# Adding the products of two neighbouring states on GpSimd before TensorE sums them

### What is the reference?

```python
def step(h, inp):
    d_t, B_t, C_t, x_t = inp
    dA = jnp.exp(d_t[..., None] * A)
    h = dA * h + (d_t * x_t)[..., None] * B_t[:, None, :]
    y = jnp.einsum('ben,bn->be', h, C_t)      # 16 states n, 256 channels e
    return (h, y)
_, ys = jax.lax.scan(step, h0, xs)
y = ys.transpose(1, 0, 2) + D_skip * xi
y = y * jax.nn.silu(z)
return y @ out_proj_w
```

### Which lines change?

GpSimd still multiplies each state by its row of C. After the second state of a pair it also adds the two products in place, and TensorE adds only the sum: its first half of the channels in the odd unit after the pair, its second half in the next odd unit, at the start of the unit. `h` gets three buffers and `hc` four, and the waits that guard them move back by as much. TensorE spreads B at the end of an even unit's expert products, no longer at the start of an odd unit, and starts the accumulating banks at the beginning of unit 3. The three bf16 terms of B are written in the reverse order of partitions, with one copy and one buffer (`bc_mid`) less. The Gelu step goes from unit 8 to 9.

```diff
 NW = 3
+NHB = 3
+NC_BUF = 4
 LAG = 20
...
     "E_gather": 22, "E_combine": 28,
-    "F_act": 8, "F_norm": 21,
+    "F_act": 9, "F_norm": 21,
     "A_load": 7, "A_squares": 10, "A_norm": 11, "A_silu": 18, "A_one": 19, "A_gate": 20,
...
         bc_rest = th_z[0:3 * 2 * NS, 1, :]
-        bc_mid = sb("bc_mid", [3 * 2 * NS, T], BF16)
         bc_rest2 = tokens[0:3 * 2 * NS, :, :].rearrange("p j d -> p (j d)")
...
         decay = sb("decay", [P, ND, NH, T])
-        h = sb("h", [P, 2, NH, T])
+        h = sb("h", [P, NHB, NH, T])
         carry = [sb(f"carry{q}", [P, NS, NH]) for q in range(2)]
-        hc = sb("hc", [P, 2, NH, T])
+        hc = sb("hc", [P, NC_BUF, NH, T])
         c_rows = sb("c_rows", [P, 2, 2 * T])
...
 
-                wait(pool, added, s.count("B", NS, n - 1))
-                pool.tensor_tensor(out=hc[:, n % 2, :, :], in0=h[:, n % 2, :, :],
+                if n % 2 == 1:
+                    wait(pool, added, s.count("B", NS // 2, m - 1))
+                total = s.count("B", NS, n)
+                pool.tensor_tensor(out=hc[:, total % NC_BUF, :, :], in0=h[:, total % NHB, :, :],
                                    in1=c_rows[:, m % 2, n % 2 * T:(n % 2 + 1) * T].unsqueeze(1).to_broadcast([P, NH, T]),
                                    op=ALU.mult).then_inc(hc_ready, 1)
+                if n % 2 == 1:
+                    pool.wait_ge(hc_ready, total + 1)
+                    pool.tensor_tensor(out=hc[:, total % NC_BUF, :, :], in0=hc[:, total % NC_BUF, :, :],
+                                       in1=hc[:, (total - 1) % NC_BUF, :, :], op=ALU.add).then_inc(paired, 1)
 
...
                 act.wait_ge(scanned, s.count(stage, NS * NH, (n + 1) * NH))
-                act.activation(carry[q][:, n, :], h[:, n % 2, :, T - 1], ACT.Copy).then_inc(carried, 1)
+                act.activation(carry[q][:, n, :], h[:, s.count(stage, NS, n) % NHB, :, T - 1],
+                               ACT.Copy).then_inc(carried, 1)
 
...
 
-            def add_state(s, stage, n):
-
-                pe.wait_ge(hc_ready, s.count(stage, NS, n + 1))
-                for half in range(NH):
-                    last = pe.matmul(state_bank[half][:, :], ident[:, :], hc[:, n % 2, half, :], start=False,
-                                     stop=(n == NS - 1))
-                last.then_inc(added, 1)
+            def add_pair(s, k, half):
+
+                if s.has("C") and k == WHEN["C_last"] + 1:
+                    stage, m = "C", NS // 2 - 1
+                elif s.has("B") and k > 3 and k % 4 == (1, 3)[half]:
+                    stage, m = "B", (k - 5 - 2 * half) // 4
+                else:
+                    return
+                pe.wait_ge(paired, s.count(stage, NS // 2, m + 1))
+                add = pe.matmul(state_bank[half][:, :], ident[:, :], hc[:, s.count(stage, NS, 2 * m + 1) % NC_BUF, half, :],
+                                start=False, stop=(m == NS // 2 - 1))
+                if half == NH - 1:
+                    add.then_inc(added, 1)
 
             def iteration(s):
                 for k in range(UNITS):
+                    if s.has("B") and k == WHEN["B_init"]:
+                        start_states(s)
+                    for half in range(NH):
+                        add_pair(s, k, half)
                     for stage, g in (("tail", k + UNITS), ("D", k)):
                         if s.has(stage):
                             tile_first(s, stage, g)
-                    if s.has("B"):
-                        if k % 2 == 1 and k < UNITS - 1:
-                            spread_b(s, "B", (k + 1) // 2)
                     if s.has("A") and k == UNITS - 1:
                         spread_b(s, "A", 0)
                     for stage, g in (("tail", k + UNITS), ("D", k)):
                         if s.has(stage):
                             tile_second(s, stage, g)
-                    if s.has("C") and k == WHEN["C_last"] + 1:
-                        add_state(s, "C", NS - 1)
+                    if s.has("B") and k % 2 == 0 and k < UNITS - 2:
+                        spread_b(s, "B", k // 2 + 1)
                     if s.has("C"):
...
                             last.then_inc(misc_filled, 1)
-                    if s.has("B") and k == WHEN["B_init"]:
-                        start_states(s)
-                    if s.has("B") and k % 2 == 1 and k > 1:
-                        add_state(s, "B", k // 2 - 1)
                     if s.has("C"):
...
                     if half == 0:
-                        wait(dve, carried, s.count("B", NS, n - 1))
-                        wait(dve, hc_ready, s.count("B", NS, n - 1))
-                    dve.tensor_tensor_scan(out=h[:, n % 2, half, :], data0=decay[:, n % ND, half, :], data1=u_bank[:, :],
+                        wait(dve, carried, s.count("B", NS, n + 1 - NHB))
+                        wait(dve, hc_ready, s.count("B", NS, n + 1 - NHB))
+                    dve.tensor_tensor_scan(out=h[:, s.count("B", NS, n) % NHB, half, :], data0=decay[:, n % ND, half, :], data1=u_bank[:, :],
                                            initial=carry[q][:, n, half:half + 1], op0=ALU.mult,
...
                 if k == WHEN["C_gate"]:
-                    dve.wait_ge(added, s.count("C", NS, NS))
+                    dve.wait_ge(added, s.count("C", NS // 2, NS // 2))
                     for half in range(NH):
...
                     dve.wait_ge(rest_ready, s.count("A", 1, 1))
-                    dve.tensor_copy(bc_mid[:, :], bc_rest).then_inc(mid_ready, 1)
+                    dve.tensor_copy(bc[q][0:4 * NS, :], bc_rest[0:4 * NS, :]).then_inc(mid_ready, 1)
                     dve.wait_ge(mid_ready, s.count("A", 1, 1))
-                    dve.tensor_tensor(out=bc_rest2[:, :], in0=bc_rest, in1=bc_mid[:, :],
+                    dve.tensor_tensor(out=bc_rest2[0:2 * NS, :], in0=bc_rest[0:2 * NS, :], in1=bc[q][0:2 * NS, :],
                                       op=ALU.subtract).then_inc(rest2_ready, 1)
-                    dve.tensor_copy(bc[q][2 * NS:4 * NS, :], bc_mid[2 * NS:4 * NS, :]).then_inc(bc_ready, 1)
                     dve.wait_ge(rest2_ready, s.count("A", 1, 1))
-                    dve.tensor_copy(bc[q][4 * NS:6 * NS, :], bc_rest2[4 * NS:6 * NS, :]).then_inc(bc_ready, 3)
+                    dve.tensor_copy(bc[q][0:2 * NS, :], bc_rest2[0:2 * NS, :]).then_inc(bc_ready, 4)
                 if k == WHEN["A_delta"]:
```

More of the change, by code:

```diff
@@ L285, in build @@
             sem("carried"), sem("added"))
+        paired = sem("paired")
         y_ready, ss2_ready, ms2_ready, rstd2_ready, hn_ready, acc_init = (
```

### What does the profiler show before the change?

How to read it: one execution, slowest core, us unless ns; L and a number is a source line. 1 busy time by engine, 2 the same in 40 slices (tenths; PEclk the granted TensorE clock), 3 DMA queues, 4 the chain that set the end, 5 groups by cost and what they waited for, 6 DMA issues and landing times. The chain is left out here.

```text
span 1196.0 us, 14723 instructions
## 1 busy us (share of the span) xinstructions
PE 936.4 (78%) x4488; PEld 593.2 (50%) x4488; DVE 868.8 (73%) x1265; ACT 533.7 (45%) x1159; POOL 579.9 (48%) x449
## 2 busy tenths in 40 slices
PE   3467667887987999799979897999889878767714
PEld 1022233566555655565646654665556556666501
DVE  2286988888889689969897889888997984333210
ACT  1534534535553546454554555465536433422301
POOL 1164557345664367545664556456744672231041
PEclk9678889999999999899989999999999999998956
DMA  4110113446444445443444435345444463464400
GB/s 117 36 62 36 54 45 129 138 162 204 140 146 155 141 135 191 146 158 126 162 165 162 161 135 188 133 153 181 143 158 155 163 202 124 142 214 152 126 29 9
DMA packets 81536, 160.72 MB, mean 134 GB/s; under 512 B 12337, under 2 KB 55442, under 8 KB 81458
## 3 DMA queue, kind: packets, MB, share of 16 engines
q1 hardware_dynamic: 77362, 151.38, 38.2%
q0 software_dynamic: 4096, 8.40, 2.2%
HBM read 143.35 MB, written 16.38 MB: 134 GB/s over the span
## 5 line engine op out<-in xcount | busy, mean ns | idle before, releaser
L556 POOL TENSOR_TENSOR hc<-h,c_rows 128x1024 f32<-128x1024 f32 x128 | 306.6, 2395 | 310.2 <-DVE h L1002 263.6
L1002 DVE TENSOR_TENSOR_SCAN h<-decay,carry,bank 128x512 f32<-128x512 f32 x256 | 327.5, 1279 | 25.6 <-ACT decay L586 0.9
L827 PE MATMUL bank<-hc,ident 128*128 128x512 f32 x512 | 266.8, 647 | 0.0
L994 DVE TENSOR_TENSOR bank<-dx,bank 128x512 f32<-128x512 f32 x256 | 177.2, 692 | 48.9 <-PE bank L771 40.7
L790 PEld LDWEIGHTS bank<-xsT,w_tile 128*128 128x128 f32 x960 | 130.1, 206 | 117.6 <-issue 108.3
L790 PE MATMUL bank<-xsT,w_tile 128*128 128x128 f32 x960 | 144.7, 298 | 51.7 <-DVE th_gate L1011 38.7
L586 ACT ACTIVATE decay<-delta,a_neg 128x512 f32<-128x512 f32 x256 | 169.4, 713 | 0.4 <-DVE delta L1183 0.3
L1011 DVE SCALAR_TENSOR_TENSOR th_gate<-th_gate,bank 128x512 f32<-128x512 f32 x120 | 81.2, 676 | 107.2 <-ACT th_gate L617 106.3
L617 ACT ACTIVATE th_gate<-bank 128x512 f32<-128x512 f32 x120 | 71.5, 596 | 179.3 <-PE bank L790 178.9
L827 PEld LDWEIGHTS bank<-hc,ident 128*128 128x128 f32 x512 | 105.0, 206 | 82.9 <-issue 76.7
L801 PE MATMUL bank<-xsT,w_tile 128*128 128x128 f32 x960 | 134.5, 286 | 0.0
(11 more groups left out here) (157 smaller groups left out, 1066.5 us busy)
## 6 DMA issues: line engine op xcount, KB each, us to landing
w_tile<-in_L_attn_experts SPq DMA_DIRECT2D x120, 768.0 KB, 4.4
c_rows<-c_dram SPq DMA_DIRECT2D x64, 512.0 KB, 5.1
xs<-xs_dram SPq DMA_DIRECT2D x120, 64.0 KB, 3.9
ys_dram<-ys SPq DMA_DIRECT2D x120, 64.0 KB, 4.1
x_in<-in_L_attn_hidden_states SPq DMA_DIRECT2D x8, 256.0 KB, 2.9
out<-y_out SPq DMA_DIRECT2D x8, 256.0 KB, 2.4
xs_dram<-h SPq DMA_DIRECT2D x2, 960.0 KB, 6.4
xs_dram<-hn,slot POOLq DMA_INDIRECT x64
```

Of the source, the lines that this page charges most:

```text
L556: pool.tensor_tensor(out=hc[:, n % 2, :, :], in0=h[:, n % 2, :, :], in1=c_rows[:, m % 2, n % 2 * T:(n % 2 + 1) * T].unsqueeze(1).to_broadc ...
L827: last = pe.matmul(state_bank[half][:, :], ident[:, :], hc[:, n % 2, half, :], start=False, stop=(n == NS - 1))
L994: dve.tensor_tensor(out=u_bank[:, :], in0=dx[q][:, half, :], in1=b_bank[:, :], op=ALU.mult).then_inc(u_ready, 1)
L1002: dve.tensor_tensor_scan(out=h[:, n % 2, half, :], data0=decay[:, n % ND, half, :], data1=u_bank[:, :], initial=carry[q][:, n, half:half + ...
```

### What were the times without the change?

| | |
|---|---|
| median of 3 runs | 1194.38 us (1192.89 to 1195.23) |
| time of the profiled execution | 1197.71 us |
| its span in the trace | 1196.0 us |
| PE (TensorE) busy | 936.4 us, 78% |
| DVE (VectorE) busy | 868.8 us, 73% |
| POOL (GpSimd) busy | 579.9 us, 48% |
| ACT (ScalarE) busy | 533.7 us, 45% |
| granted TensorE clock, mean | 0.916 |

### Faster or slower?

The kernel now needs 2.3% more time.

The changed kernel takes 1223.1 us (median of 4 runs, 1220.81 to 1226.25) against 1194.81 us before: the ratio is 1.0229, with a 95% interval of 1.0181 to 1.0277. It is slower by 28 us, where 1146 us were forecast.

A forecast was written before the change was run, and what follows sets the result against it. TensorE and VectorE, both nearly full, were taken to bound each 126.27 us chunk. About 6 us won back in each of eight chunks gives 48 us off 1194.81: 1146 us, 8 times in 10 between 1112 and 1177.

The forecast's parts named there:

- GpSimd's additions: 8 additions per chunk at 2.36 us, 19 us; GpSimd goes from about 70 to 89 us, below the chunk's time.
- The gain: VectorE's waits for TensorE shrink by about 6 us per chunk; eight chunks give 48 us.
- VectorE's waits for the tanh and for B: From 200 to 1000 us, 35.2 and 26.0 us, or 9.7 us per chunk; about 6 of these come back.
- The way to the other side: Pairs ready late beside GpSimd's scatters and gathers stall TensorE, 1 us on each of 64: about 1215 us; slower, chance 0.11.

### Why was the prediction wrong?

**The main cause: GpSimd's additions were priced at nothing, and they cost 33 to 35 us.** The prediction counted the additions only against GpSimd's own time: 19 us more per chunk, for which it has room. It has, and the 19 us came as counted (153 us in 8 chunks). But while GpSimd runs such an addition, a VectorE operation with both inputs in SBUF doesn't get on: a product of 64 elements per partition that takes 225 ns took 2.04 us and ended 0.1 us after the addition, and the first step of splitting B took 1548 ns on average instead of 669. The 64 additions put into the kernel before, with nobody reading the sums, raised its time from 1194.9 to 1227.5 us. The changed kernel without them took 1188.3 us instead of 1223.1, with VectorE busy for 29.3 us less of the 34.8. Where the other 5 us lie was not separated; VectorE's wait for the gathered expert results, 23.5 us with the additions and 16.9 without, is one candidate.

The trace of the kernel before held the warning. Under GpSimd's product with the row of C, VectorE's step that weighs the chosen experts, 0.17 us when nothing holds it, took 1.96 us, and its eight runs were busy for 13.9 us.

The Trainium skill's page "SBUF — State Buffer" states the rule in its section "Who interferes with whom": a VectorE instruction with two SBUF inputs contends with a GpSimd instruction that reads SBUF, and the later of the two is blocked until the first has ended. The traces agree for GpSimd's products and additions of 1024 elements per partition: VectorE's 64-element product, begun 0.4 us after the addition, ended with it, a comparison with two SBUF inputs, begun in the same instant as the addition, took only 0.19 us, and operations with an input in PSUM did not grow (the scan took 1280 ns with the additions and 1279 without). They differ for a small GpSimd step, and there the measurement decides: inside a GpSimd operation on 4 elements per partition that lasted 1.02 us, a VectorE product with two SBUF inputs took its usual 0.23 us.

**The gain was mis-sized: 21 us instead of 48.** The prediction took VectorE's waits for the tanh and for B, 9.7 us per chunk, as caused by TensorE's additions, and expected 6 of them back. With half of TensorE's additions gone from the kernel before and nothing else changed, it took 1173.6 us, 21.4 us less, and in the 800 us from 200 to 1000 these waits fell only from 61.2 to 53.4 us (over the whole run from 147.0 to 130.3). That VectorE waits for TensorE doesn't say that TensorE is late with work: TensorE waits for VectorE in turn. In the same 800 us its gate products waited 34.8 us for VectorE's expert operation before, and 67.6 us with half of the additions gone.

**TensorE's new order was given no term, and it costs 18 us.** The change also moves TensorE's additions, its spreading of B and the start of its accumulating banks within a round. With these three put back, the changed kernel went from 1223.1 to 1205.2 us. Spreading B behind the expert products did end most of VectorE's wait for B (8.5 us instead of 26.4), but the additions now stand ahead of the transposes that open an expert tile, and the spread ahead of the other products of its unit: ScalarE's wait for the transposes was 198.9 us instead of 84.6, and VectorE's for the tanh 53.6 instead of 22.2. Which of the three moves costs most stays open.

**The way to the other side was the wrong one.** The prediction's strongest case for a slowdown was a pair that comes late, with TensorE waiting for it. Its 1215 us lay near the outcome, but by luck: 1 us on each of 64 pairs, on top of the forecast, makes 1146 + 64 = 1210 us and not 1215, and the cause was another. With the additions made and not waited for, the kernel took 1223.7 us, as with the wait: the late pairs cost nothing that can be measured.

**Not the clock.** The granted TensorE clock fell from 0.916 to 0.867 on average, and the gate products grew from 298 to 305 ns. But the kernels at 0.879 (half of TensorE's additions gone), 0.869 (no additions on GpSimd) and 0.854 (old order) were all faster than the change, and with TensorE's additions doubled the clock rose to 0.901 and the time to 1269.8 us. TensorE's products other than the additions were busy 717 us in the change and 670 before, so the lower clock may take part of the gain, which was not tested; it doesn't make the loss.

The steps add up along one path: 1195.0 us before, 1173.6 with half of TensorE's additions gone, 1188.3 with the rest of the change but without GpSimd's additions, and 1223.1 with them.

### What carries over to other kernels?

An engine with idle time isn't free if its work holds up the engine that bounds the kernel: before work is moved to GpSimd beside a busy VectorE, list VectorE's operations with two inputs in SBUF, and look in the trace at what each loses when it meets a GpSimd operation. A cheap test is to add the new work to the old kernel with nobody reading its result; here that alone showed 32.6 us. And a wait of the bounding engine for another is a gain only as far as it shrinks when that other engine's work is taken away, which is to be tried by itself before the rest of a change is built on it.

### What did the runs show of the hardware beyond what was expected?

A short VectorE operation can stretch far: one took 2.04 us instead of 0.23, nine times as long, when it started 0.4 us after a GpSimd addition of 2.40 us. And a lower mean granted clock of TensorE did not go with a longer time in these runs: of the kernels tried the fastest ran at a mean of 0.879 and the slowest at 0.901.
